# Gated cross-attention: queries laid side by side, and the mask added as four 64x64 products

### What is the reference?

```python
q_nope = (q_c @ W_uq).reshape(b, lq, H, HD).transpose(0, 2, 1, 3)
q_rope = _rope((q_c @ W_qr).reshape(b, lq, H, R).transpose(0, 2, 1, 3), lq)
...
scores = (einsum('bhqd,bkhd->bhqk', q_nope, k_nope) + einsum('bhqr,bkr->bhqk', q_rope, k_rope)) * scale
good = (k_ids <= qs) & (k_ids >= qs - LOOKBACK)
scores = where(good[:, None, :, :], scores, NEG)
attn = softmax(scores, axis=-1)
out = einsum('bhqk,bkhd->bqhd', attn, v).reshape(b, lq, H * HD)
return out @ W_o
```

### What was edited?

The plain queries of both heads are kept in one tile Qn, the rotated ones in another, Qr, each head in its own 64 partitions. So one copy and one add fill what two filled before, and a head's scores become eight products of 64 rows each, four plain and four rotated, issued in turn for the two heads. The mask product of 128x128 becomes four of 64x64, one for each quadrant of the array; two of them need rows of the mask in the other half of the partitions, for which a second mask copy with its halves swapped is made (twelve more VectorE steps in the expert loop, two more small loads). On TensorE the projections for round u + 2 now precede the transposes, the products with the values lag two rounds, and the output pieces start one round later; on ScalarE the exponentials precede the copy of the transposes.

```diff
-        Q = WE[:, 0:2048].rearrange("p (u h n) -> p u h n", u=2, h=2)
+        Qn = WE[:, 0:1024].rearrange("p (u n) -> p u n", u=2)
+        Qr = WE[:, 1024:2048].rearrange("p (u n) -> p u n", u=2)
...
-                nc.scalar.activation(Q[0:64, u % 2, 0, :], bank(2)[0:64, :], ACT.Copy)
-                nc.scalar.activation(Q[64:128, u % 2, 1, :], bank(2)[64:128, :], ACT.Copy).then_inc(s.q_n, 1)
+                nc.scalar.activation(Qn[:, u % 2, :], bank(2), ACT.Copy).then_inc(s.q_n, 1)
...
             def scores(u):
                 g = u // 8
-                pe.wait_ge(s.q_n, u + 1)
-                for a, keys in enumerate((K01, K10)):
-                    pe.wait_ge(s.q_r, 2 * u + a + 1)
+                for a in range(2):
                     if u >= 1:
                         pe.wait_ge(s.exp_done, 2 * u - 1 + a)
-                    mm(bank(a), identb, maskb[:, 4 * g:4 * g + 4, :].rearrange("p b k -> p (b k)"), start=True, stop=False)
+                for c in range(2):
+                    for a in range(2):
+                        lo = 64 * a
+                        mm(bank(a)[64 * c:64 * c + 64, :], identb[lo:lo + 64, lo:lo + 64],
+                           maskb[a ^ c][g][lo:lo + 64, :, :].rearrange("p b k -> p (b k)"), start=True, stop=False)
+                pe.wait_ge(s.q_n, u + 1)
+                for part, q in enumerate((Qn, Qr)):
+                    if part == 1:
+                        pe.wait_ge(s.q_r, u + 1)
                     for b in range(4):
-                        ins = mm(bank(a)[:, b * 128:(b + 1) * 128], Q[:, u % 2, a, b * 128:(b + 1) * 128], keys[:, 4 * g + b, :],
-                                 start=False, stop=(b == 3))
-                    ins.then_inc(s.s_ready, 1)
+                        for a in range(2):
+                            lo = 64 * a
+                            ins = mm(bank(a)[:, b * 128:(b + 1) * 128], q[lo:lo + 64, u % 2, b * 128:(b + 1) * 128],
+                                     (K01, K10)[a ^ part][lo:lo + 64, 4 * g + b, :], start=False, stop=(part == 1 and b == 3))
+                            if part == 1 and b == 3:
+                                ins.then_inc(s.s_ready, 1)
...
-            for u in range(33):
+            for u in range(34):
...
                     scores(u)
+                if u + 2 < 32:
+                    project(u + 2)
                 if 1 <= u < 32:
                     transpose_probs(u - 1)
-                if u >= 9:
+                if u >= 10:
...
-                    out_piece(u - 9, 4)
+                    out_piece(u - 10, 4)
...
-                if u + 2 < 32:
-                    project(u + 2)
-                if u >= 1:
-                    attend(u - 1)
+                if u >= 2:
+                    attend(u - 2)
...
-                if 8 <= n < 20:
+                if 8 <= n < 32:
                     mask((n - 8) // 3, (n - 8) % 3)
```

More of the change, by code:

```diff
@@ L72, in flamingo_kernel @@
         WD = WE[:, DK * E * 2 * I:].rearrange("p (e d) -> p e d", e=E)
-        sWgu = sb("sWgu", [128, DK, 2, I])
-        sWdn = sb("sWdn", [128, D])
+        sW = sb("sW", [128, DK * 2 * I + D])
+        sWgu = sW[:, 0:DK * 2 * I].rearrange("p (k a c) -> p k a c", k=DK, a=2)
+        sWdn = sW[:, DK * 2 * I:]
         Wr = sb("Wr", [128, DK, E])
@@ L94, in flamingo_kernel @@
         tok = sb("tok", [128, NB], i32)
-        zk = sb("zk", [NH0, 384])
+        zka = sb("zka", [128, 384])
+        zk = zka[0:NH0, :]
         dsb = sb("dsb", [NH0, 1])
@@ L103, in flamingo_kernel @@
         eid = sb("eid", [128, NB], i32)
-        segi = sb("segi", [128, B], i32)
-        segf = sb("segf", [128, B])
+        segi = sb("segi", [128, 2, B], i32)
+        segf = sb("segf", [128, 2, B])
         AR = sb("AR", [128, 15872])
@@ L121, in flamingo_kernel @@
         KVr = ar(4096, 1024).rearrange("p (b c) -> p b c", b=B)
-        maskb = ar(5120, 1024).bitcast(bf16).rearrange("p (b k) -> p b k", b=B)
+        maskb = [[ar(5120 + 256 * c, 256) for c in range(4)], [sW[:, 256 * c:256 * c + 256] for c in range(3)] + [zka[:, 0:256]]]
+        maskb = [[v.bitcast(bf16).rearrange("p (b k) -> p b k", b=4) for v in half] for half in maskb]
         RT = ar(6144, 2048)
@@ L395, in _ @@
             sp.dma_start(Wdqs[:, :, :], Wdq.rearrange("(k p) c -> p k c", p=128)).then_inc(s.ab_w, 16)
-            sp.dma_start(segi[:, :], segT).then_inc(s.seg, 16)
+            sp.dma_start(segi[:, 0, :], segT).then_inc(s.seg, 16)
+            for r in range(2):
+                sp.dma_start(segi[64 * r:64 * r + 64, 1, :], segT[64 - 64 * r:128 - 64 * r, :]).then_inc(s.seg, 16)
             for t in range(NT):
@@ L585, in _ @@
                     q_nope(u + 2)
[L586 to L590, removed]
+                if 1 <= u < 33:
+                    act.wait_ge(s.p_xp, u)
+                    if u >= 3:
+                        act.wait_ge(s.pv_ready, u - 2)
+                    nc.scalar.activation(PT[:, (u - 1) % 2], bank(5, 2).rearrange("p a (i q) -> p (a i) q", i=4), ACT.Copy).then_inc(s.pt_sb, 1)
+                if u >= 2:
+                    act.wait_ge(s.pv_ready, u - 1)
+                    if u - 2 >= 16:
+                        act.wait_ge(s.op_ready, 8 * ((u - 2) // 8 - 1))
+                    nc.scalar.activation(OT[(u - 2) // 8 % 2][:, (u - 2) % 8, :, :], bank(7).rearrange("p (b q) -> p b q", b=4),
                                          ACT.Copy).then_inc(s.ot_ready, 1)
@@ L820, in latent @@
                 if g >= 2:
-                    pe.wait_ge(s.res3, 8 * (g - 1) + LATENT[c] - 8)
+                    pe.wait_ge(s.res3, 8 * (g - 1) + LATENT[c] - 9)
                 elif g == 1 and c == 0:
@@ L998, in _ @@
             project(1)
-            pe.wait_ge(s.mask, 4)
+            pe.wait_ge(s.mask, 8)
             pe.wait_ge(s.kr_sb, 1)
             pe.wait_ge(s.kr_mul, 2)
-            for u in range(33):
+            for u in range(34):
                 g, m = u // 8, u % 8
@@ L1019, in _ @@
                         pe.wait_ge(s.split_lo, FFN_ROWS.index(v) + 1)
-                    elif v >= 9:
-                        pe.wait_ge(s.res3, u - 9)
-                    out_piece(u - 9, 4)
+                    elif v >= 10:
+                        pe.wait_ge(s.res3, u - 10)
+                    out_piece(u - 10, 4)
                 if u == 32:
@@ L1033, in _ @@
                 if u in FFN_ROWS:
-                    pe.wait_ge(s.res3, u - 8)
+                    pe.wait_ge(s.res3, u - 9)
                     rows(0, FFN_ROWS.index(u))
@@ L1195, in _ @@
                 if u >= 2:
[L1196 to L1200, removed]
+                    pool.wait_ge(s.s_ready, 2 * u)
+                tt(Qr[:, u % 2, :], ra[:, u % 2, :], rbm[:, u % 2, :], ALU.add).then_inc(s.q_r, 1)
+                pool.wait_ge(s.q_r, u + 1)
                 if 0 <= v + 2 < 24 and (v + 2) % 8 < 4:
@@ L1409, in mask @@
                     link(tt(d, cf[:, C_K4:C_K4 + 128].unsqueeze(1).to_broadcast([128, 4, 128]),
-                            segf[:, 4 * c:4 * c + 4].unsqueeze(2).to_broadcast([128, 4, 128]), ALU.subtract))
+                            segf[:, c // 4, 4 * (c % 4):4 * (c % 4) + 4].unsqueeze(2).to_broadcast([128, 4, 128]), ALU.subtract))
                 elif step == 1:
@@ L1413, in mask @@
                 else:
-                    ts(maskb[:, 4 * c:4 * c + 4, :], d, (LOOKBACK / 2.0) ** 2, NEG, ALU.is_gt, ALU.mult).then_inc(s.mask, 1)
+                    ts(maskb[c // 4][c % 4], d, (LOOKBACK / 2.0) ** 2, NEG, ALU.is_gt, ALU.mult).then_inc(s.mask, 1)
                     dve.wait_ge(s.mask, c + 1)
-            dve.wait_ge(s.seg, 16)
-            link(nc.vector.tensor_copy(segf[:, :], segi[:, :]))
+            dve.wait_ge(s.seg, 48)
+            link(nc.vector.tensor_copy(segf[:, :, :], segi[:, :, :]))
             for n in range(NB + 2):
-                if 8 <= n < 20:
+                if 8 <= n < 32:
                     mask((n - 8) // 3, (n - 8) % 3)
@@ L1460, in rope @@
                 if u >= 2:
-                    dve.wait_ge(s.q_r, 2 * u - 2)
+                    dve.wait_ge(s.q_r, u - 1)
                 for dst, w in ((rbm, sinT), (ra, cosT)):
@@ L1571, in _ @@
                         h = slice(4 * a, 4 * a + 4)
-                        dve.wait_ge(s.s_ready, 2 * u + a + 1)
+                        dve.wait_ge(s.s_ready, 2 * u + 2)
                         red(nm[:, u % 2, h], bank(a).rearrange("p (i k) -> p i k", i=4), AX, ALU.max, negate=True).then_inc(s.max_ready, 1)
@@ L1577, in _ @@
                     scales()
-                if u >= 9:
-                    residual(u - 9, 4)
+                if u >= 10:
+                    residual(u - 10, 4)
                 if 0 <= u - 1 < 24 and (u - 1) % 8 < 4:
@@ L1583, in _ @@
                     rows(0)
+                if u + 2 < 32:
+                    rope(u + 2)
                 if u < 32:
@@ L1587, in _ @@
```

(4 more changed lines are left out.)

### What did one profiled run look like?

One profiled execution on the slowest core, in us unless ns is written; L12 is line 12 of the kernel. 1 busy time (PEld: TensorE's weight loads), 2 busy tenths in 40 slices (PEclk: granted clock), 3 DMA queues, 4 the chain that ended last, 5 costly groups with the idle time before them and its releaser, 6 DMA issues.

```text
span 605.6 us, 10905 instructions
## 1 busy us (share of the span) xinstructions
PE 546.0 (90%) x3566; PEld 412.4 (68%) x3566; DVE 446.9 (74%) x1055; ACT 305.0 (50%) x908; POOL 267.3 (44%) x359
## 2 busy tenths in 40 slices
PE   0899899969999997777999899999999988899996
PEld 0677679547888864455666787878787767675554
DVE  4899997795764448789669976798668777557764
ACT  2711313503343334365887676776786756425552
POOL 3768882265555506377337731684333342000000
PEclk9999997979999999788999999999999999999999
DMA  7991101917777642011001100114000000000111
GB/s 231 354 312 54 36 18 45 248 43 217 202 212 208 139 126 71 0 36 35 2 2 37 36 1 1 37 33 142 1 1 2 1 1 2 2 1 11 34 36 61
DMA packets 40206, 45.85 MB, mean 76 GB/s; under 512 B 11470, under 2 KB 33304, under 8 KB 40152
## 3 DMA queue, kind: packets, MB, share of 16 engines
q1 hardware_dynamic: 29176, 28.11, 15.3%
q0 software_dynamic: 3792, 10.36, 7.2%
q10 hardware_dynamic: 7184, 6.69, 3.3%
HBM read 32.67 MB, written 12.48 MB: 75 GB/s over the span
## 4 chain that ended last, share of the span: by engine, by line
PE 63%; DVE 18%; ACT 8%; issue 6%; POOL 2%; DMA 2%; DVEq 0%; SPq 0%; ACTq 0%; POOLq 0%
PE PS L795 7%; PE PS L898 7%; PE PS L974 5%; PE PS L652 5%; PE PS L869 5%; ACT WE L581 4%; PE PS L811 3%; PE PS L889 3%; PE PS L878 3%; PE PS L988 3%; PE PS L856 2%; PE PS L671 2%; DVE WE L1463 2%; PE PS L854 2%; DVE AR L1377 2%
## 5 line engine op out<-in xcount | busy, mean ns | idle before, releaser
L1197 POOL TENSOR_TENSOR WE<-WE 64x512 f32<-64x512 f32 x32 | 43.3, 1352 | 121.4 <-issue 96.0
L581 ACT ACTIVATE WE<-PS,R 128x128 f32<-128x128 f32 x256 | 89.8, 382 | 12.2 <-DVE R L1573 12.2
L869 PEld LDWEIGHTS PS<-AR,WE 128*128 128x128 f32 x512 | 69.3, 196 | 3.5 <-issue 1.3
L869 PE MATMUL PS<-AR,WE 128*128 128x128 f32 x512 | 69.3, 280 | 0.0
L652 PE MATMUL PS<-AR 128*128 128x336 f32 (+1 forms) x192 | 51.4, 419 | 18.4 <-DMA AR<-Z 13.8
L573 ACT ACTIVATE WE<-PS 128x1024 f32<-128x1024 f32 x32 | 32.8, 1024 | 62.2 <-PE PS L878 59.3
L1161 POOL DMA_INDIRECT XN<-Xn,tok x47 | 44.7, 951 | 36.0 <-PE PS L780 30.4
L581 ACT ACTIVATION_READ_ACCUMULATOR WE<-PS,R 128x1 f32 x256 | 56.9, 222 | 0.0
L652 PEld LDWEIGHTS PS<-AR 128*128 128x128 f32 x192 | 36.2, 196 | 29.9 <-issue 20.5
L1112 POOL TENSOR_TENSOR AR<-CT 128x224 f32<-128x224 f32 (+6 forms) x105 | 46.8, 481 | 12.1 <-PE PS L652 12.1
L795 PE MATMUL PS<-WE,XN 128*128 x188 | 50.0, 388 | 1.4 <-ACT XN L506 0.9
(11 more groups left out here) (205 smaller groups left out, 1232.9 us busy)
## 6 DMA issues: line engine op xcount, KB each, us to landing
YG<-XN ACTq DMA_DIRECT2D x47, 128.0 KB, 3.4
X<-in_x SPq DMA_DIRECT2D x4, 512.0 KB, 6.2
AR<-Z SPq DMA_DIRECT2D x4, 512.0 KB, 9.3
WE<-in_Wd SPq DMA_DIRECT2D x1, 2048.0 KB, 13.2
Xn<-XN SPq DMA_DIRECT2D x16, 128.0 KB, 1.7
AR<-in_Wo SPq DMA_DIRECT2D x1, 2048.0 KB, 9.9
Xm<-X SPq DMA_DIRECT2D x32, 64.0 KB
X<-Xm SPq DMA_DIRECT2D x8, 256.0 KB, 3.8
```

The costliest lines, as they stand in the source:

```text
L581: ins = nc.scalar.activation(P[:, u % 2, i, :], bank(a)[:, b * 128:(b + 1) * 128], ACT.Exp, bias=nm[:, u % 2, i:i + 1], accum_out=rs[:, u ...
L869: ins = mm(bank(a)[:, b * 128:(b + 1) * 128], Q[:, u % 2, a, b * 128:(b + 1) * 128], keys[:, 4 * g + b, :], start=False, stop=(b == 3))
L1197: tt(Q[64:128, u % 2, 0, :], ra[64:128, u % 2, :], rbm[64:128, u % 2, :], ALU.add).then_inc(s.q_r, 1)
```

### How long did it take before?

| what | value |
|---|---|
| median of three runs | 607.76 us |
| profiled execution, its own time | 607.4 us |
| its span | 605.6 us |
| TensorE (PE) busy | 546.0 us, 90% |
| VectorE (DVE) busy | 446.9 us, 74% |
| ScalarE (ACT) busy | 305.0 us, 50% |
| GpSimd (POOL) busy | 267.3 us, 44% |
| chain that ended last | PE 63%, DVE 18%, ACT 8%, issue 6% |
| 345 to 545 us: PE, DVE, ACT busy | 193.27, 146.75, 130.60 us of 200 |
| granted clock there | 1.00 |
| plain-half query copies in that stage (L533, L534) | mean 603 and 592 ns |
| rotated-half adds, GpSimd (L1197, L1199) | mean 1392 and 1367 ns from 350 us to 545 us |

### Faster or slower?

Faster: a run takes 0.59% less time than it did.

The kernel after takes 605.12 us in the median (18 runs, 601.5 to 607.39), the kernel before 607.62 us beside it: a ratio of 0.9941, with a 95% interval of 0.9922 to 0.9959. That is 2.5 us by the medians and 3.6 us by the ratio (607.6 x 0.0059), where 7.8 were forecast.

What follows compares the result with a forecast made beforehand. TensorE was taken as the limit in the 32 attention rounds, 7.72 us per steady round. Sum: 607.8 - 0.6 (products) - 8 (early waits) + 1 (mask steps) = about 600 us, range 587 to 630.

Steps and rivals of the forecast that it cites:

- the waits: TensorE's waits in early attention rounds, 7.01 us against 5.93 needed: the new order removes 8 us of them over the loop.
- changing the array's shape seems to cost 0.10 us: TensorE's attention rounds: 0.32 against 0.22 us at the first mask; two more changes add 0.2 us a round.
- the products thus gain nothing: TensorE's 32 attention rounds: 0.2 us for shape changes against 0.22 saved on the mask, about -0.6 us in all.
- The saving on the mask: Mask on TensorE: four 64x64 products, if quadrants run together, take one full product's 0.22 us, so 0.22 less a round.
- Pairs of half-row products run together: Scores on TensorE: halves of the array run together, so pairs of scores again take about 1.78 us.
- GpSimd's saved half add: Attention rounds on GpSimd: the saved 1.3 us is off the path, except where TensorE waits.
- The mask steps: VectorE's twelve further mask steps fall in the expert stage, where it waits; they cost 1 us.
- The other side: Scores: 32 half-row weight loads a round don't overlap, 3.2 us for 1.78, kernel near 650 us; chance of slower 0.30.
- The milder form: Scores on TensorE: pairs at the values' 64 ns a record add 0.26 us a round and eat the gain.

### Why was the prediction right in direction and too large?

**The cause of the measured outcome.** Two effects of opposite sign. The new order of the engines alone, on the old products, took 600.68 us where the kernel before took 607.37 (ratio 0.9889): it removes TensorE's waits in the early rounds, of which the longest fall from 7.01 to 5.93 us. The new layout gives half to two thirds of that back (3.2 us by the two ratios, 4.4 by the medians): its products lengthen every steady round of TensorE from 7.72 to 7.92 us, since the array changes its shape twice more in each. The whole change thus ends at 605.12 us, beside 607.62 for the kernel before.

**Right: the waits.** The prediction took TensorE's waits in the early rounds as the thing to gain and put 8 us on them. The order alone gained 6.7 us (607.4 x 0.0111; 4.1 to 9.4 by its interval). By one trace of each kernel about 6 us of waits went (the table below: 65.5 - 63.6 and 225.4 - 219.4, less 97.5 - 95.7 for an output piece that moves behind the rounds), so the 8 were of the right kind and some 2 too many. The gain needs both halves of the order: with exponentials first and values two rounds late alone the kernel took 605.76 us, with projections first alone 611.02 us, for in each TensorE waits at another place of the ring of scores, exponentials, copy and transposes.

**Wrong: the price of a change of shape.** The shape changes where a product uses the array in other pieces (128x128, 64x128, 128x64 or 64x64) than the product before it. The step that failed is "changing the array's shape seems to cost 0.10 us", read from the first mask after the values, and with it "the products thus gain nothing". The saving on the mask was sized rightly: 0.20 us measured, 0.22 predicted. Pairs of half-row products run together, as argued. But into the scores the change cost 0.21 us, and out of them 0.19: 0.40 a round, where 0.2 was allowed. The mask product that the prediction read has a short weight load (100 ns in the mean, where those of scores and projections take 188 to 192), and the price seems to go with that load, as the last section tells. The products are a loss of 0.40 - 0.20 = 0.20 us a round, 32 x 0.20 = 6.4 us of TensorE's time, not a gain of 0.6. With a projection put between the two halves of the scores, and no work added, the round took 8.32 us and the kernel 620.8: 0.40 us for two further changes.

The Trainium skill, "TensorEngine Tiling (Array Packing)", section Tiling Modes, says that tiles work independently and that a change of the tiling mode drains TensorE. The trace agrees in that pairs run together and that each change costs 0.10 to 0.21 us; that a drain is what costs them it does not show.

**Why not all 6.4 us show.** The intervals of the two ratios, taken together, leave anything from about 0.2 to 6 us for what the layout takes back of the order's gain, so the times alone do not settle it. The traces, one execution of each kernel, say more when they are cut at the same events. Rounds count from the first, whose mask product stands at 254.97 us in the kernel before, not at 281; all in us:

| kernel | start of the last expert activation to the end of the fourth round's scores | 28 rounds, to the end of the last round's scores | from there to the end |
|---|---|---|---|
| before | 65.5 | 225.4 | 95.7 |
| order alone | 63.6 | 219.4 | 97.5 |
| layout alone | 59.9 | 231.3 | 95.6 |
| after | 59.8 | 224.7 | 97.3 |

In the 28 rounds the layout costs 224.7 - 219.4 = 5.3 us on the new order and 231.3 - 225.4 = 5.9 on the old, where 28 x 0.20 are 5.6: in the sum the price is paid almost whole, though single rounds differ by waits that come or go (between the eleventh and the twelfth scores 8.5 us after and 9.8 with the order alone). Ahead of them the layout gains, 63.6 - 59.8 = 3.8 us and 65.5 - 59.9 = 5.6. So the layout without the new order took 608.92 us, beside 607.37 before, and not the 613.8 that 32 x 0.20 would make of it.

The prediction had put GpSimd's saved half add off the path, except where TensorE waits. In these first rounds it waits: in the kernel before for rows that VectorE combines and normalises (start us, us, what [idle before]).

```profile
277.21 1.32 POOL L1199 TENSOR_TENSOR WE<-WE 64x512 f32<-64x512 f32 x1
277.45 1.37 DVE L1448 SCALAR_TENSOR_TENSOR X<-AR,wcB,X 128x256 f32<-128x256 f32 x1
...
279.42 0.58 DVE L1227 TENSOR_SCALAR XN<-X,mv,rstd 128x256 f32<-128x256 f32 x1
280.10 1.09 PE L832 MATMUL PS<-cf,XN 128*128 128x128 f32 x4 [3.37 <-issue]
```

The kernel after, with one add of 128 partitions in place of two of 64, and later, at the same place:

```profile
275.06 1.26 POOL L1211 TENSOR_TENSOR WE<-WE 128x512 f32<-128x512 f32 x1 [1.91 <-PE PS L882]
276.64 0.48 DVE L1460 SCALAR_TENSOR_TENSOR X<-AR,wcB,X 128x256 f32<-128x256 f32 x1
278.73 0.66 PE L837 MATMUL PS<-cf,XN 128*128 128x128 f32 x4
```

VectorE's second combining step takes 1.37 us beside a GpSimd add and 0.48 after the add's end. In the kernel before, 12 of its 16 executions take 1.37 or 1.38 us, in the kernel after one; the mean there is 540 ns:

```profile
L1460 DVE SCALAR_TENSOR_TENSOR X<-AR,wcB,X 128x256 f32<-128x256 f32 x16 | 8.6, 540 | 0.6
```

TensorE's wait for these rows is 3.37 us before, 2.20 with the order alone, 0.45 with the layout alone, and none in the kernel after. That the single, later add makes the gain of the first rounds fits all this, but it is argued: no run had it on the old products.

**The mask steps.** The prediction took 1 us for VectorE's twelve further steps in the expert stage. From the first to the last of that stage's 47 activations the trace has 219.1 - 141.6 = 77.5 us before and 221.9 - 144.0 = 77.9 after: 0.4 us. Over all eight traces that stretch takes 77.2 to 78.7 us without the twelve steps and 77.9 to 79.5 with them, so 1 us is neither shown nor excluded.

**The other side.** The way to a slower kernel was that the weight loads of the half-row products would not overlap, for 3.2 us of scores a round. They took 1.99 us with 32 loads of 188 ns in the mean (6.0 us, if none overlapped), so the loads do overlap. The milder form, 64 ns a record, gives a like sum (32 records in 1.99 us are 62 ns each), but for the wrong reason: it is a price for each change and not for each record, as the round of 8.32 us shows, in which no record was added and only the shape changed twice more.

### What carries over to other kernels?

Before products are cut to pieces of the array, count the changes of shape in a loop and price each by what the trace has beside that very product: here four pieces saved 0.20 us on the mask, and the half-row scores beside them cost 0.40. A change of layout and one of order should be timed apart, for here the order alone was the better kernel (600.68 against 605.12 us). And where engines wait for each other in a ring, moving one link may only move the wait: each half of this order was worth little or less than nothing, and both together 6.7 us.

### What was not expected of the hardware?

The price of a change of shape is not one number; it seems to follow the weight load of the product behind it. From 350 to 545 us, TensorE's weight loads of the kernel after (L882 scores, L892 transposes, L903 values, L859 first projection, L873 mask; xcount | busy us, mean ns | idle before):

```profile
L882 PEld LDWEIGHTS PS<-AR,WE 64*128 64x128 f32 x608 | 35.4, 188 | 4.3 <-issue 3.4 <-ACT WE L539 0.9
...
L892 PEld LDWEIGHTS PS<-cf,WE 128*128 128x128 f32 x160 | 18.5, 141 | 11.3 <-issue 7.4 <-DVE WE L1601 3.7
...
L903 PEld LDWEIGHTS PS<-WE,AR 128*64 128x64 f32 x336 | 17.9, 136 | 2.6 <-issue 0.2
L859 PEld LDWEIGHTS PS<-XN,WN 96*128 96x128 f32 x34 | 5.1, 188 | 2.1
...
L873 PEld LDWEIGHTS PS<-AR,cb 64*64 64x64 bf16 x38 | 2.3, 103 | 8.6 <-ACT WE L581 4.9 <-issue 3.6
```

The extra that each took as the first product of a new shape: scores 0.21 us (load 188 ns), projection 0.19 (188), transposes 0.14 (141, in the run with the layout alone), values 1.02 - 0.89 = 0.13 (136), mask 0.34 - 0.22 = 0.12 (103). The mask of 128x128 in the kernel before fits too, with 0.32 - 0.22 = 0.10 us behind the values (from 350 to 545 us):

```profile
L867 PEld LDWEIGHTS PS<-AR,cb 128*128 128x128 bf16 x40 | 4.0, 100 | 4.8 <-issue 4.8
```

It looks as if the first weight load of a new shape cannot hide behind the product ahead of it. That fits all six, but it is argued and was not tried by itself.

Half-row products on the two halves of the array ran in pairs at the full rate even with a weight load for each: 16 records took 1.09 us, 0.20 of it for the change of shape. And VectorE's combining step of 128x256 took 0.48 us with no GpSimd add beside it and 1.37 where such an add had begun just before it, although the step itself did not change. In the kernel before, the step from 277.45 us ended at 278.82, 0.29 us after the add beside it (277.21 + 1.32 = 278.53), as if it had to wait for the add.
